# Half of the channel statistics from VectorE to ScalarE, moments computed inside the group loop, output stored in pairs of groups

### What does this kernel compute?

```python
def _ln_c(v, eps=1e-6):                       # over the 512 channels, for each pixel
    m = jnp.mean(v, axis=1, keepdims=True)
    s = jnp.var(v, axis=1, keepdims=True)
    return (v - m) / jnp.sqrt(s + eps)

def _L0_conv_ref(x, bias, up_filter, down_filter):
    y = _upfirdn2d_sep(x, up_filter, UP, 1, PADDING, float(UP * UP))      # 64x64 -> 138x138, 12 taps
    y = y + bias[None, :, None, None]
    y = jnp.where(y >= 0, y, y * SLOPE) * GAIN
    y = jnp.clip(y, -CLAMP, CLAMP)
    return _upfirdn2d_sep(y, down_filter, 1, DOWN, (0, 0, 0, 0), 1.0)     # back to 64x64

x = x + _L0_conv_ref(_ln_c(x), ...)
t = _to_tokens(x)
t = t + _L0_ffn_ref(_ln_t(t), ...)            # experts: not touched by the change
x = _from_tokens(t, x)
```

### What was edited?

In each lead VectorE runs one `bn_stats` (the even column) and ScalarE takes the odd column with two activations over 128 strided elements per partition, a scaled copy and a scaled square, each with an accumulated sum as its result. The code of `boundary` is split over the last four leads of an image (there, lead 0 of the four does the statistics of all four leads, 1 the channel sums, 2 the matmul and the variance, 3 the root and the reciprocal), and one more reduction is added for ScalarE's sums. Two groups share one bank of `o_ps`, one addition on VectorE and one store; the pipeline's lag grows from 10 to 12. `parts` is zeroed once. The diff, cut to its core:

```diff
@@ -84,6 +84,9 @@
         zeros = sb("zeros", [P, FILL * 576])
         ring = sb("x_ring", [P, RING, W])
         parts = sb("parts", [P, NCH, W, 6])
+        ACOLS = W // 2
+        act_sums = sb("act_sums", [P, 2, ACOLS, NCH])
+        unused = sb("unused", [P, 2, SPAN * JG], F16)
         means2 = sb("means2", [P, NCH, W, 2])
         sums = sb("sums", [P, 2, W])
         mom = sb("moments", [P, 2, W])
...
@@ -128,22 +132,27 @@
         s_st, s_fill = [sem("stored_even"), sem("stored_odd")], sem("scratch_zeroed")
 
         FIRST = 12
-        LAG = 10
-
-        def over_groups(eng, lead, boundary):
-
+        LAG = 12
+
+        def over_groups(eng, lead, boundary, first_moments=lambda: None):
+
+            first_moments()
             boundary(0)
             for k in range(FIRST):
                 lead(k, k % 4, NI > 1)
-            with eng.Fori(FIRST // 4, G // 4) as i:
+            with eng.Fori(FIRST // 4, G // 4 - 1) as i:
                 for u in range(4):
                     lead(i * 4 + u, u, NI > 1)
+            for u in range(4):
+                lead(G - 4 + u, u, NI > 1, u if NI > 1 else None)
             if NI > 2:
                 with eng.Fori(1, NI - 1) as n:
                     boundary(n)
-                    with eng.Fori(0, G // 4) as i:
+                    with eng.Fori(0, G // 4 - 1) as i:
                         for u in range(4):
                             lead(n * G + i * 4 + u, u, True)
+                    for u in range(4):
+                        lead(n * G + (G - 4 + u), u, True, u)
             if NI > 1:
                 boundary(NI - 1)
                 with eng.Fori((NI - 1) * G // 4, NG // 4) as i:
...
@@ -285,16 +295,33 @@
         def _(act):
             for k, t in consts.items():
                 act.dma_start(stage[:, at[k]:at[k] + shapes[k]], t).then_inc(s_const, 16)
-            act.wait_ge(s_zero, 5)
+            act.wait_ge(s_zero, 6)
             for r in (0, 32):
                 act.dma_start(b_row[r:r + 1, :], bias.rearrange("(a c) -> a c", a=1)).then_inc(s_bias, 16)
                 act.dma_start(b_col[r:r + CG, :], bias_cols).then_inc(s_bias, 16)
 
-            def boundary(n):
+            def column_sums(n, k, done):
+
+                wait(act, s_asum, done)
+                c, col = k % SPAN, k % SPAN * 2 + 1
+                src = (ring[:, bass.ds((n % 2) * PAIRS + (k // SPAN) * (SPAN * JG), SPAN * JG), bass.ds(col, 1)]
+                       .rearrange("p j w -> p (j w)"))
+                for q, (f, scale) in enumerate(((ACT.Copy, 1.0 / PART), (ACT.Square, PART ** -0.5))):
+                    act.activation(unused[:, q], src, f, scale=scale,
+                                   accum_out=act_sums[:, q:q + 1, bass.ds(c, 1), bass.ds(k // SPAN, 1)]
+                                   .rearrange("p a b c -> p (a b c)")).then_inc(s_asum, 1)
+
+            def deviation(n):
                 act.wait_ge(s_var, n + 1)
                 act.activation(std[:], mom[:, 1, :], ACT.Sqrt).then_inc(s_std, 1)
 
-            def lead(k, u, stats_too):
+            def first_moments():
+                deviation(0)
+
+            def boundary(n):
+                state["n"] = n
+
+            def lead(k, u, stats_too, last=None):
                 s, o = u % 2, 1 - u % 2
                 g, on = gated(k, 5)
                 if on:
@@ -313,6 +340,8 @@
                         act.wait_ge(s_zmm, 2 * g + n + 1)
                         wait(act, s_zk, 2 * (g - 1) + n + 1)
                         act.activation(zr[:, a:b], z_ps[:, a:b, 0:3 * UP], ACT.Relu, scale=0.2).then_inc(s_zr, 1)
+                if last == 3:
+                    deviation(state["n"] + 1)
                 g, on = gated(k, 8)
                 if on:
                     act.wait_ge(s_zl, g + 1)
@@ -331,13 +360,23 @@
                         wait(act, s_vmm, g - 2)
                         act.activation(XD[0][:, 1 - u // 2], xn[:, 1 - u // 2], ACT.Copy).then_inc(s_xh, 1)
 
-            over_groups(act, lead, boundary)
+                if stats_too and not last:
+                    act.wait_ge(s_part, k + G - u + 1)
+                    for m in range(1 if last is None else 4):
+                        column_sums(state["n"] + 1, (k + m) % G, 2 * (k + m + G))
+
+            state = {}
+            for k in range(G):
+                if k % SPAN == 0:
+                    x_loaded(act, k // SPAN * SPAN + (SPAN - 1))
+                column_sums(0, k, 2 * k)
+            over_groups(act, lead, boundary, first_moments)
 
         @block.vector
         def _(dve):
             dve.memset(r_ps[:, 0:H], 0.0).then_inc(s_zero, 1)
             dve.memset(limit, CLAMP).then_inc(s_zero, 1)
-            dve.wait_ge(s_zero, 5)
+            dve.wait_ge(s_zero, 6)
             scale = {"up_rows": 2.0, "up_cols": -2.0 * 2.0 ** 0.5, "down_main_neg": -1.0, "down_tail_cols": -1.0}
             dve.wait_ge(s_const, 16 * len(shapes))
             for i, (k, n) in enumerate(shapes.items()):
@@ -360,34 +399,45 @@
                 dve.tensor_tensor(dst[32:64, :], src[32:64, :], dst[32:64, :], ALU.subtract).then_inc(s_cv, 1)
                 n += 3
 
-            def part(n, k, u):
+            def part(n, k, u, columns):
 
                 if u == 0:
                     x_loaded(dve, n * G + k // SPAN * SPAN + (SPAN - 1))
-                for w in range(2):
+                for w in columns:
                     col = k % SPAN * 2 + w
                     dve.bn_stats(parts[:, bass.ds(k // SPAN, 1), bass.ds(col, 1), :].rearrange("p a w f -> p (a w f)"),
                                  ring[:, bass.ds((n % 2) * PAIRS + (k // SPAN) * (SPAN * JG), SPAN * JG), bass.ds(col, 1)]
                                  .rearrange("p j w -> p (j w)")).then_inc(s_part, 1)
 
-            def boundary(n):
-
-                dve.wait_ge(s_part, (n + 1) * (NCH * W))
+            def columns(u, n=1):
+
+                return [w for w in range(2 * n) if w % 2 == 0]
+
+            def channel_sums(n):
+
+                dve.wait_ge(s_part, (n + 1) * (NCH * (W - ACOLS)))
+                dve.sem_inc(s_pass, 1)
+                dve.wait_ge(s_asum, (n + 1) * (2 * NCH * ACOLS))
                 dve.sem_inc(s_pass, 1)
                 fields = parts[:].rearrange("p a w (o f) -> p a w o f", f=3)
                 mean, spread = fields[:, :, :, :, 1:2], fields[:, :, :, :, 2:3]
                 dve.tensor_reduce(sums[:, 0, :], mean.rearrange("p a w o f -> p w a (o f)"), AX.XY, ALU.add).then_inc(s_sum, 1)
                 dve.tensor_tensor(means2[:], mean.rearrange("p a w o f -> p a w (o f)"),
                                   mean.rearrange("p a w o f -> p a w (o f)"), ALU.mult).then_inc(s_sum, 1)
-                dve.wait_ge(s_sum, 4 * n + 2)
+                dve.wait_ge(s_sum, 5 * n + 2)
                 dve.scalar_tensor_tensor(out=means2[:], in0=spread.rearrange("p a w o f -> p a w (o f)"), scalar=1.0 / PART,
                                          in1=means2[:], op0=ALU.mult, op1=ALU.add).then_inc(s_sum, 1)
-                dve.wait_ge(s_sum, 4 * n + 3)
+                dve.wait_ge(s_sum, 5 * n + 3)
                 dve.tensor_reduce(sums[:, 1, :], means2[:].rearrange("p a w o -> p w a o"), AX.XY, ALU.add).then_inc(s_sum, 1)
-                state["n"] = n
+                dve.wait_ge(s_sum, 5 * n + 4)
+                dve.tensor_reduce(sums[:].rearrange("p s (c r) -> p s c r", r=2)[:, :, :, 1:2].rearrange("p s c r -> p s (c r)"),
+                                  act_sums[:], AX.X, ALU.add).then_inc(s_sum, 1)
+
+            def variance(n, m):
+
                 dve.wait_ge(s_mom, n + 1)
-                if not isinstance(n, int) or n:
-                    dve.wait_ge(s_xn, n * (G // 2))
+                if not isinstance(m, int) or m > 0:
+                    dve.wait_ge(s_xn, m * (G // 2))
                     dve.sem_inc(s_pass, 1)
                 st = stats[:, bass.ds(n % 2, 1)].rearrange("p a b w -> p (a b) w")
                 dve.tensor_copy(mom[:], r_ps[:, 2 * W:4 * W].rearrange("p (a w) -> p a w", a=2)).then_inc(s_momr, 1)
@@ -399,10 +449,22 @@
                 dve.wait_ge(s_momr, 4 * n + 4)
 
                 dve.tensor_scalar(mom[:, 1, :], mom[:, 1, :], 0.0, LN_EPS, ALU.max, ALU.add).then_inc(s_var, 1)
+
+            def inverse(n):
+
+                st = stats[:, bass.ds(n % 2, 1)].rearrange("p a b w -> p (a b) w")
                 dve.wait_ge(s_std, n + 1)
                 dve.reciprocal(st[:, 1:2, :], std[:].unsqueeze(1)).then_inc(s_stat, 1)
 
-            def lead(k, u, stats_too):
+            def first_moments():
+                channel_sums(0)
+                variance(0, 0)
+                inverse(0)
+
+            def boundary(n):
+                state["n"] = n
+
+            def lead(k, u, stats_too, last=None):
                 s, o = u % 2, 1 - u % 2
                 g, on = gated(k, 7)
                 if on:
...
@@ -431,17 +493,24 @@
```

(90 more changed lines are left out.)

### What does the profiler show before the change?

One profiled execution on the slowest core, in us unless ns is written; L12 is line 12 of the kernel. 1 busy time (PEld: TensorE's weight loads), 2 busy tenths in 40 slices (PEclk: granted clock), 3 DMA queues, 4 the chain that ended last, 5 costly groups with the idle time before them and its releaser, 6 DMA issues. The chain is left out here.

```text
span 5856.5 us, 175584 instructions
## 1 busy us (share of the span) xinstructions
PE 5218.7 (89%) x61952; PEld 3689.0 (63%) x61953; DVE 4162.7 (71%) x8464; ACT 3799.1 (65%) x6112; POOL 3868.8 (66%) x2980
## 2 busy tenths in 40 slices
PE   4999999999999999998666667999999999999974
PEld 3878788787878888887555553444444444444444
DVE  7999999999999999997999982333333333333321
ACT  4878788787878878886998983444444444444421
POOL 4989899898989989896000005666666666676631
PEclk9999999999999999998888888999999999999986
DMA  7333333333333332223333329999999999999978
GB/s 170 105 101 105 98 109 104 101 105 97 110 93 113 104 99 86 79 80 110 135 136 118 130 98 213 222 209 220 212 217 215 214 218 212 221 209 222 211 164 322
DMA packets 1130405, 891.45 MB, mean 152 GB/s; under 512 B 848946, under 2 KB 915634, under 8 KB 1130292
## 3 DMA queue, kind: packets, MB, share of 16 engines
q1 hardware_dynamic: 1006368, 574.90, 35.4%
q0 software_dynamic: 122304, 314.64, 24.2%
q10 hardware_dynamic: 1620, 0.64, 0.1%
HBM read 382.47 MB, written 440.40 MB: 141 GB/s over the span
## 5 line engine op out<-in xcount | busy, mean ns | idle before, releaser
L248 POOL TENSOR_TENSOR z<-z_leaky,z 128x1242 f16<-128x1242 f32 x512 | 1265.1, 2471 | 241.0 <-ACT z L326 238.8
L1357 POOL DMA_INDIRECT tokens<-e_y,e_scatter_ids x512 | 803.1, 1569 | 501.1 <-ACT e_y L1403 384.1
L315 ACT ACTIVATE z_relu<-z_ps 128x828 f32<-128x828 f32 (+1 forms) x1024 | 702.9, 689 | 421.0 <-PE z_ps L449 421.0
L449 PE MATMUL z_ps<-c_up_cols_hi,v_hi 128*128 128x138 f16 (+1 forms) x5120 | 941.1, 229 | 0.0
L449 PE MATMUL z_ps<-c_up_cols_lo,v_hi 128*128 128x138 f16 (+1 forms) x5120 | 928.5, 224 | 0.0
L449 PE MATMUL z_ps<-c_up_cols_hi,v_lo 128*128 128x138 f16 (+1 forms) x5120 | 928.4, 224 | 0.0
L1458 PE MATMUL e_h_ps<-e_xt_hi,e_w_hi 128*128 128x512 f16 x2048 | 776.9, 379 | 9.3 <-DMA e_xt_lo<-e_rows 9.3
L1458 PE MATMUL e_h_ps<-e_xt_lo,e_w_hi 128*128 128x512 f16 x2048 | 776.9, 379 | 0.0
L1458 PE MATMUL e_h_ps<-e_xt_hi,e_w_lo 128*128 128x512 f16 x2048 | 776.8, 379 | 0.0
L431 DVE SCALAR_TENSOR_TENSOR z_leaky<-z_ps,z_relu 128x828 f32<-128x828 f32 (+1 forms) x1024 | 767.7, 791 | 6.7 <-ACT z_relu L315 6.7
L412 DVE TENSOR_TENSOR z_leaky<-z_leaky,v_ps 128x1242 f32<-128x1242 f32 x512 | 738.8, 1443 | 41.9 <-ACT v_hi L303 36.8
(11 more groups left out here) (229 smaller groups left out, 15501.6 us busy)
## 6 DMA issues: line engine op xcount, KB each, us to landing
e_w_f<-w_dram SPq DMA_DIRECT2D x192, 512.0 KB, 6.1
normed_rows<-zeros SPq DMA_DIRECT2D x132, 576.0 KB, 4.9
tokens<-zeros SPq DMA_DIRECT2D x132, 512.0 KB, 4.7
x_ring<-x_dram SPq DMA_DIRECT2D x128, 512.0 KB, 4.1
out_dram<-out_sb SPq DMA_DIRECT2D x512, 128.0 KB, 2.0
normed_rows<-r_rows SPq DMA_DIRECT2D x28, 1152.0 KB, 4.4
r_xs<-out_dram SPq DMA_DIRECT2D x31, 1024.0 KB, 5.1
tokens<-r_xt SPq DMA_DIRECT2D x28, 1024.0 KB, 6.5
```

The source lines that it names most:

```text
L248: pool.tensor_tensor(ZD[1][:, o].rearrange("p a b -> p (a b)"), zk[:, o], ZD[0][:, o].rearrange("p a b -> p (a b)"), ALU.subtract).then_in ...
L315: act.activation(zr[:, a:b], z_ps[:, a:b, 0:3 * UP], ACT.Relu, scale=0.2).then_inc(s_zr, 1)
L449: return pe.matmul(dst, a, b, start=first, stop=False, skip_group_check=True)
L1357: pool.indirect_dma_start(xtok, bass.IndirectOffsetOnAxis(ap=scatter_ids[:, s, t:t + 1], axis=0), yb[:, s, t], None, compute_op=ALU.add).t ...
```

### What were the times without the change?

| | |
|---|---|
| time, median of three | 5868.17 us |
| the profiled execution's own time | 5858.13 us |
| its span in the profile | 5856.5 us |
| mean granted TensorE clock | 0.958 |
| busy share PE / DVE / ACT / POOL | 89% / 71% / 65% / 66% |

### What did the forecast say?

The prediction took ScalarE to become the limit at 5.02 us a group. From 5868 us it took 50 for boundaries and 10 for groups, added 8 for first image and drain: 5816; it predicted 5815 us, range 5735 to 5905.

### Did it help?

New time over old: 1.0222, so slower.

The changed kernel takes 5994.70 us (median of four, 5992.26 to 6001.43) against 5866.73 us of the kernel before (median of four, 5859.45 to 5868.62): a ratio of 1.0222, 95% interval 1.021 to 1.0235. It is slower by 128 us, and outside the range that was predicted. The profiled execution itself took 6001.43 us, its span is 5999.8 us.

What follows compares the result with a forecast made beforehand.

Steps and rivals of the forecast that it cites:

- VectorE stops being the limit: Group loop: one `bn_stats` of 372 ns less and shorter additions outweigh the 0.21 us a group that VectorE costs.
- ScalarE becomes the limit: Group loop: two activations of about 0.3 us join 4.2 us of ScalarE work; 5.02 us a group, from 4.8 to 5.2.
- a gain of 10: 448 groups with statistics: 10 us saved in all at 5.02 us a group.
- The range given for this term: 448 groups with statistics: somewhere between a gain of 90 us and a loss of 70.
- A boundary between images costs 12 us: Boundaries: about 12 us each with the slow restart; spread over four leads, 7 us saved at each of seven, about 50.
- the old 5.04 us a group: Group loop before the change: 77 groups in 400 us, with a boundary of some 12 us in it.
- The first image's statistics on ScalarE cost 5 us: Start: 64 columns of two activations on ScalarE end some 5 us later than before.
- The prediction's own way to a loss: Group loop: activations of 0.5 us or more between `z_ps` and `z_leaky`, 5.25 us a group, about 5912 us; slower overall 0.19.

### Why was the prediction wrong?

**The main cause of the 128 us is the place of ScalarE's sums, not their amount.** They stood at the end of each lead, right ahead of `v_hi`, for which VectorE's clip and `v_lo` and then TensorE's `v_ps` wait. That moved `v_hi` by 0.83 us, a chain that closes every second group came to 10.70 us, and a group took 5.36 us instead of 5.10. With the same sums between `w_hi` and `z_relu` the kernel took 5855.8 us, 139 us less than the change (5994.7 us), at 5.05 us a group. With the sums behind `z_relu`, that is again between it and the next `v_hi`, it took 6084.4 us. With all statistics on VectorE it took 5866.7 us. The second cause is the start: the first image's sums on ScalarE made it 25 us later.

`v_hi` started only when ScalarE was through with the sums (607.68 us in the changed kernel), though TensorE's last matmul into its input `v_ps` had ended at 606.09 us. The Trainium skill, "PSUM — Partial Sum Buffer", "Engine vs sequencer instructions", says that ScalarE's queue is strictly first in, first out. The trace agrees with that.

Point by point:

- *With one `bn_stats` a group less, VectorE stops being the limit: right.* Its busy time fell from 199.4 to 177.8 of 200 us, and it was 189.3 at the faster pace with the sums between `w_hi` and `z_relu`.
- *ScalarE becomes the limit with 4.8 to 5.2 us of work, so a group takes about 5.02 us: this is the step that failed.* The price of the work was fair: two activations of about 0.42 us and two accumulator reads of 0.19 us, which overlap to 0.83 us, on 4.2 us of other work make 5.03 us, and well placed they ran at 5.05 us. But the work of an engine was taken for the pace of a loop. ScalarE was only busy 183 of 200 us at 5.36 us a group; it waited for `z_ps` in every second group (0.88 us), because TensorE had waited for `v_lo`, and that for the late `v_hi`. Against an old pace of 5.10 us this cost 0.27 us in each of the 448 groups with statistics, 120 us, where a gain of 10 was forecast. The range given for this term ended at a loss of 70.
- *A boundary between images costs 12 us, and moving its steps into the last four leads saves 7 of them, 50 us in all: wrong twice.* From an image's 335.2 us and 64 groups at 5.097 us it had cost 9 us; the 12 had been read from its first ten microseconds and a restart, and the old 5.04 us a group rested on it. In the changed kernel it costs 7.7 us (351.0 less 64 groups at 5.364 us). So seven boundaries saved about 9 us. Spreading moves VectorE's steps into the group loop but VectorE still has to do them, and TensorE still waits for it there (5.3 us for `v_lo` in three waits between 753 and 775 us of the changed kernel). With all statistics on VectorE, spread moments, paired output and the longer lag together changed nothing (ratio 1.0003): the boundary was about 1 us cheaper, and a group 0.02 us dearer (5.12 us).
- *The first image's statistics on ScalarE cost 5 us: too small.* Their 64 pairs of sums took ScalarE 0.94 us each, from 26.3 to 86.5 us, and VectorE waited 33.5 us for the last; the first reciprocal came at 91.3 us instead of 66.5, and at 66.3 with the statistics on VectorE. That is 24.8 us.
- *The prediction's own way to a loss, 5912 us, if an accumulated activation costs 0.5 us or more in the chain from `z_ps` to `z_leaky`: the right direction.* It looked at ScalarE's position in a chain, but it did not name `v_hi`, put the group at 5.25 us and asked for dear activations. They cost 0.42 us each, reads included, and the place was enough for 5.36 us.

The sum with the measured terms: +25 (start), +120 (448 groups), -9 (seven boundaries), -3 (the last image), gives about +133 us, against 134.4 us by which the last addition of the phase came later in the profiled executions, and +128 us in the medians.

### What carries over to other kernels?

Work that moves to an engine with free time has to go where that engine stands idle, ahead of the instruction that waits, not where it is convenient in the code. List what the next instructions of that engine release elsewhere, and look whether one of them is in the loop that sets the pace. Only work whose input has long been ready fits in such a gap: `x_hi`, moved to this one, waited up to 3.1 us for its input in every second group, and the kernel took 6650.4 us, 656 us more than the change. And an engine's busy time gives a bound of the pace, not the pace.

### What did the runs show of the hardware?

An activation with an accumulated sum has a second instruction, ACTIVATION_READ_ACCUMULATOR, of 193 ns (median of 1024). The activation over 128 elements at a stride of 64 took 421 ns (median of 1024), more than the 328 ns of the 160-element one in the kernel before; whether the stride or the sum makes the difference was not separated. The two overlap: in the loop one activation with its read advanced ScalarE by 0.42 us (606.85 to 607.27 us).

Some of VectorE's small steps grew when they ran beside GpSimd. In the changed kernel's boundary, first VectorE, then GpSimd:

```profile
763.53 1.33 DVE L446 TENSOR_TENSOR moments<-moments 128x64 f32<-128x64 f32 x1
...
765.32 1.05 DVE L451 TENSOR_SCALAR moments<-moments 128x64 f32<-128x64 f32 x1
```

```profile
763.52 1.26 POOL L266 TENSOR_TENSOR x_less_mean<-x_ring,stats 128x512 f32 x1
...
765.17 1.16 POOL L279 TENSOR_TENSOR x_lo<-xn,x_hi 128x512 f16<-128x512 f32 x1
```

In the kernel before, where GpSimd was idle at that point, the first took 218 ns and the second 194 ns, at every boundary. Here each ends within 0.1 us of the end of a GpSimd instruction. Which step is caught differs from boundary to boundary: the first has a median of 216 ns and a maximum of 1339 ns over eight, the second a median of 360 and a maximum of 1052 ns. The Trainium skill, "SBUF — State Buffer", "Who interferes with whom", says that a VectorE instruction with two SBUF inputs contends with a GpSimd instruction that reads SBUF. The first of these rows, 1.33 us instead of 0.22, agrees. The growth may be a part of why spreading the moments gave so little; no run tried it alone.
